# Between two attentions of a decoder: norms tile by tile in place, the bias added ahead of the attention, half a value product moved behind the last units, queries interleaved

## What was changed

- The projection bias is added to the residual rows on VectorE ahead of the first unit of the self-attention, from a copy that is loaded earlier to another place; the addition after the projection goes.
- The sum with the residual is written in place, and each tile runs through sum, statistics, power and norm by itself, between the projections of the next tiles; the transposes of the first normed tile stand before the fourth projection.
- In the last iteration one of the two value products (12 matmuls) leaves the units and stands behind the last one, between transposes; the other is spread over the last four units.
- The first query weights are loaded and split earlier, the keys and values of the first group are split between the norms.
- The fourth query tile is cut in halves with query transposes between them; the scores of the second unit come before the first unit's softmax, in spare banks; the transposes of the fourth query tile go into the first unit, and with them the split of the second group's query weights (`wq_high_parts(1, 1)`).

```diff
-        bpb = at("bpb", [P, D], F32, x3.at)
+        bpb = at("bpb", [P, D], F32, base + KEEP + (2 * B * S2 + 3 * P) * 4)
...
+        AO_BANK = (1, 0, 1, 0)
+        NEXT_BANK = (SPARE, 7)
+        TQ_BANK = (6, 4, 6, 6)
...
+            sp.dma_start(bpb[:], bp.partition_broadcast(P)).then_inc(d_bp, 16)
...
-            sp.wait_ge(kv_done, 4 * CT)
+            sp.wait_ge(kv_done, 4 * CT - 2)
 
             wq_g = wqT.rearrange("(c p) n -> p c n", p=P)
             wo_g = woT.rearrange("(h p) n -> p h n", p=P)
             sp.dma_start(stg[:], wq_g[:, :, 0:D]).then_inc(d_stg, 16)
-            sp.dma_start(bpb[:], bp.partition_broadcast(P)).then_inc(d_bp, 16)
+            sp.wait_ge(kv_done, 4 * CT)
             sp.dma_start(mk[:], amask.rearrange("(q p) n -> p q n", p=P)).then_inc(d_mk, 16)
...
-            for pair in PAIRS_OF_TILES:
-                wq_low(0, pair)
-                for t in pair:
-                    ln_power(3 * T + t)
+            pool.wait_ge(kv_done, 4 * CT)
+            wq_low(0)
...
+            ln_power(3 * T)
             keys_low(0, 0)
+            ln_power(3 * T + 1)
             keys_low(0, 1)
+            ln_power(3 * T + 2)
             values_low(0, 0)
-            query_power(0, 0)
+            ln_power(3 * T + 3)
             values_low(0, 1)
-            for t in range(1, T):
+            for t in range(T):
                 query_power(t, t % 2)
             wq_low(1)
...
+            def wq_high_half(g, n, h):
+
+                act.wait_ge(d_stg, n * 16 + 16)
+                act.wait_ge(q_done, g * T)
+                act.activation(wqh[:, 2 * h:2 * h + 2, :], stg[:, 2 * h:2 * h + 2, :], ACT.Copy).then_inc(wq_high, 1)
...
+                    wq_high_half(0, 0, 0)
+                    transposed_out(i, 7)
...
-            transposed_out(CT - 1, 7)
-
-            for t in range(T):
+            wq_high_half(0, 0, 1)
+
+            def ao_high(t):
...
-            wq_high_parts(0, 0)
-            for b in range(B):
-                keys_high(0, b)
-            for b in range(B):
-                values_high(0, b)
+            ao_high(0)
+            ao_high(1)
+            ao_high(2)
+            act.wait_ge(kv_done, 4 * CT)
+            keys_high(0, 0)
+            ao_high(3)
+            keys_high(0, 1)
             xt_high_parts(4 * T)
+            values_high(0, 0)
             xt_high_parts(4 * T + 1)
-            act.wait_ge(ln_done, 4 * T)
+            values_high(0, 1)
+            act.wait_ge(k_sum, 2 * CT)
             query_square(0, 0)
             xt_high_parts(4 * T + 2)
-            query_square(1, 1)
+            query_raw(1, 1)
             xt_high_parts(4 * T + 3)
+            query_squared(1, 1)
+            query_square(2, 0)
             query_high(0, 0)
-            query_square(2, 0)
             query_high(1, 1)
             query_square(3, 1)
             scores_exp(0, 0)
             query_high(2, 2)
-            query_high(3, 3)
-            wq_high_parts(1, 1)
...
+                    if first and u == 0:
+                        query_high(3, 3)
+                        wq_high_parts(1, 1)
...
+            dve.wait_ge(d_bp, 16)
+            for t in range(T):
+                dve.wait_ge(ln_done, 2 * T + t + 1)
+                dve.wait_ge(xt_psum, 2 * T + t + 1)
+                dve.tensor_tensor(xr[:, t, :], xr[:, t, :], bpb[:], ALU.add).then_inc(xr_biased, 1)
...
-            dve.wait_ge(d_bp, 16)
-            for t in range(T):
+            def ao_low(t):
                 dve.wait_ge(xt_high, T + t + 1)
-                dve.tensor_tensor(atl[:, :, t * P:(t + 1) * P], bank[t % 2][:].rearrange("p (c q) -> p c q", c=C),
+                dve.tensor_tensor(atl[:, :, t * P:(t + 1) * P], bank[AO_BANK[t]][:].rearrange("p (c q) -> p c q", c=C),
                                   ath[:, :, t * P:(t + 1) * P].bitcast(F32), ALU.subtract).then_inc(xt_ready, 1)
-            for pair in PAIRS_OF_TILES:
-                for t in pair:
-                    dve.wait_ge(gemm_done, 2 * T + t + 1)
-                    row_free(t, 3)
-                    mark(t, dve.tensor_tensor(yrow(t), bank[PROJ_BANK[t]][:], xr[:, t, :], ALU.add))
-                if pair[0]:
-                    xt_low_parts(4 * T)
-                    xt_low_parts(4 * T + 1)
-                for t in pair:
-                    until(t)
-                    mark(t, dve.tensor_tensor(yrow(t), yrow(t), bpb[:], ALU.add))
-                moments_of(pair, 3, yrow)
-                normalise(pair, 3, yrow)
+
+            def projected_sum(t):
+                dve.wait_ge(gemm_done, 2 * T + t + 1)
+                dve.wait_ge(xr_biased, t + 1)
+                mark(t, dve.tensor_tensor(xr[:, t, :], bank[PROJ_BANK[t]][:], xr[:, t, :], ALU.add))
+
+            ao_low(0)
+            ao_low(1)
+            projected_sum(0)
+            row_sums(0)
+            ao_low(2)
+            row_moments(0)
+            projected_sum(1)
+            row_norm(3 * T)
+            ao_low(3)
+            row_sums(1)
+            row_moments(1)
+            projected_sum(2)
+            row_norm(3 * T + 1)
+            xt_low_parts(4 * T)
+            row_sums(2)
+            row_moments(2)
+            projected_sum(3)
+            row_norm(3 * T + 2)
+            xt_low_parts(4 * T + 1)
+            row_sums(3)
+            row_moments(3)
+            row_norm(3 * T + 3)
+            xt_low_parts(4 * T + 2)
...
             query_sum(0, 0)
-            xt_low_parts(4 * T + 2)
             query_rows(0, 0)
+            xt_low_parts(4 * T + 3)
             query_sum(1, 1)
-            xt_low_parts(4 * T + 3)
+            query_rows(1, 1)
             query_low(0, 0)
-            query_rows(1, 1)
             query_sum(2, 0)
             query_low(1, 1)
+            scores_max(0, 0)
             query_rows(2, 0)
-            scores_max(0, 0)
+            probs_norm(0, 0)
             query_sum(3, 1)
-            probs_norm(0, 0)
+            scores_max(0, 1)
             query_low(2, 2)
             query_rows(3, 1)
-            query_low(3, 3)
...
-                    if more and u < 7:
+                    if first and u == 0:
+                        query_low(3, 3)
+                    elif more and u < 7:
...
-                    context_half(u // 2, (2, 3) if u % 2 else (0, 1))
+                    if not last or u < 4:
+                        context_half(u // 2, (2, 3) if u % 2 else (0, 1))
+                    elif u % 2:
+                        context_half(2, (2, 3) if u == 7 else (0, 1))
                     if u >= 2:
                         probs_values(i, u - 2)
                     elif not first:
@@ -1812,8 +1867,16 @@
                         transpose_keys(0)
                     if u in (5, 6) and not last:
                         transpose_stack(i * 2 + 2, i * 6 + u, u - 5)
-                    if u == 7:
+                    if u == 7 and not last:
                         transpose_keys(1)
+                if last:
+                    transpose_probs(i, 6)
+                    context_half(3, (0, 1))
+                    transpose_probs(i, 7)
+                    probs_values(i, 6)
+                    transpose_keys(1)
+                    context_half(3, (2, 3))
+                    probs_values(i, 7)
...
-            for u in (6, 7):
-                transpose_probs(CT - 1, u)
-            for u in (6, 7):
-                probs_values(CT - 1, u)
...
-            pe.wait_ge(v_out, 2 * CT)
             for t in range(T):
                 pe.wait_ge(xt_ready, 3 * T + t + 1)
+                if t == T - 1:
+                    pe.wait_ge(v_out, 2 * CT)
                 for c in range(C):
                     s = slice(t * P, (t + 1) * P)
                     ins = product(bank[PROJ_BANK[t]][:], ath[:, c, s], atl[:, c, s], wph[:, c], wpl[:, c],
@@ -1851,6 +1911,10 @@
                 ins.then_inc(gemm_done, 1)
                 if t + 2 < T:
                     transpose_ao(t + 2)
+                if t == 2:
+                    pe.wait_ge(xt_ready, 4 * T)
+                    transpose_ln(4, 0, 3)
+            transpose_ln(4, 1, 3)
...
-            transpose_ln(4, 0, 3)
-            transpose_ln(4, 1, 3)
             for t in range(T):
                 pe.wait_ge(xt_ready, 4 * T + t + 1)
-                query_chunk(t, t, range(C), 0)
+                if t < T - 1:
+                    query_chunk(t, t, range(C), 0)
                 if t < 2:
                     transpose_ln(4, t + 2, 3)
-                if t in (1, 2):
-                    transpose_queries(t - 1, t - 1)
+            transpose_queries(0, 0)
+            query_chunk(3, 3, (0, 1), 0)
+            transpose_queries(1, 1)
+            query_chunk(3, 3, (2, 3), 0)
             unit_scores(0, 0)
+            unit_scores(0, 1)
             transpose_queries(2, 0)
-            transpose_queries(3, 1)
 
             def pe_group(g, more):
                 first = isinstance(g, int) and g == 0
@@ -1947,10 +2016,14 @@
```

(49 more changed lines are left out.)

## The computation

```python
# fourth: x is [2, 256, 512], 32 heads of 16
out = jnp.einsum('bhqk,bkhd->bqhd', attn, v).reshape(B, S, HIDDEN)
return out @ w_proj + b_proj
...
# fifth: context [2, 512, 512], 32 query heads, 8 key/value heads of 128
q = (hidden_states @ q_proj_w.T).reshape(B, Q, NUM_HEADS, HEAD_DIM).transpose(0, 2, 1, 3)
k = (cross_attention_states @ k_proj_w.T).reshape(B, KV, NUM_KV_HEADS, HEAD_DIM).transpose(0, 2, 1, 3)
v = (cross_attention_states @ v_proj_w.T).reshape(B, KV, NUM_KV_HEADS, HEAD_DIM).transpose(0, 2, 1, 3)
q = rmsnorm(q, q_norm_w)
...
scores = jnp.einsum('bhqd,bhkd->bhqk', q, k) * scale + attention_mask
attn = jax.nn.softmax(scores.astype(jnp.float32), axis=-1).astype(q.dtype)
out = jnp.einsum('bhqk,bhkd->bhqd', attn, v)
...
x = _layernorm(x + _L1_attn_ref(...), axis=-1)
x = _layernorm(x + _L1_xattn_ref(x, ctx_4096, ...), axis=-1)
```

## The kernel as it stood

| | before |
|---|---|
| time, median of 3 | 826.06 us |
| profiled execution | 826.11 us, span 824.3 us |
| TensorE busy | 750.3 us, 91% of the span |
| VectorE busy | 629.0 us, 76% |
| ScalarE busy | 483.2 us, 59% |
| GpSimd busy | 330.7 us, 40% |
| TensorE busy from 300 to 370 us of the span | 53.7 of 70 us |
| granted clock in six of those seven stretches of 10 us | 0.66, 0.66, 1.00, 0.66, 1.00, 0.72 (300 to 360 us) |

### One profiled run, no edit

How to read it: one execution, slowest core, us unless ns; L and a number is a source line. 1 busy time by engine, 2 the same in 40 slices (tenths; PEclk the granted TensorE clock), 3 DMA queues, 4 the chain that set the end, 5 groups by cost and what they waited for, 6 DMA issues and landing times.

```text
span 824.3 us, 14850 instructions
## 1 busy us (share of the span) xinstructions
PE 750.3 (91%) x4574; PEld 613.1 (74%) x4575; DVE 629.0 (76%) x1642; ACT 483.2 (59%) x1091; POOL 330.7 (40%) x322
## 2 busy tenths in 40 slices
PE   4885979999999978879999999999999999998876
PEld 2353867777777756658888888888888888887765
DVE  3779438888888874777978978879788787888665
ACT  2752327777777853367656666566666666656410
POOL 0166755455445432524423434245224441413331
PEclk9887989999999988889999999999999999999978
DMA  8620200000000120111101110111011101020001
GB/s 309 242 103 8 108 1 9 6 15 13 13 13 13 52 90 1 52 52 52 33 20 52 51 51 0 51 51 51 2 49 51 51 0 51 9 94 27 14 0 52
DMA packets 21828, 39.36 MB, mean 48 GB/s; under 512 B 1760, under 2 KB 6368, under 8 KB 21792
## 3 DMA queue, kind: packets, MB, share of 16 engines
q1 hardware_dynamic: 21792, 38.91, 13.8%
HBM read 37.86 MB, written 1.05 MB: 47 GB/s over the span
## 4 chain that ended last, share of the span: by engine, by line
PE 64%; DVE 17%; ACT 9%; issue 7%; DMA 1%; POOL 1%; DVEq 0%; SPq 0%; POOLq 0%; ACTq 0%
PE bank L1579 16%; PE bank L1581 16%; PE bank L1580 16%; PE bank L1901 6%; ACT rowp L799 2%; DVE ptl L1419 2%; PE bank L1602 1%; PE bank L1729 1%; DVE rowp L1305 1%; PE bank L1739 1%; ACT wqh L873 1%; PE bank L1872 1%; DMA xr<-in_x 1%; ACT px L911 1%; PE bank L1754 1%
## 5 line engine op out<-in xcount | busy, mean ns | idle before, releaser
L911 ACT ACTIVATE px<-px,small 128x512 f32<-128x512 f32 x128 | 91.5, 716 | 122.0 <-DVE small L1404 122.0
L1419 DVE TENSOR_TENSOR ptl<-bank,pth 128x512 fp32r<-128x512 f32 x128 | 82.3, 683 | 8.1 <-ACT pth L917 7.0
L578 POOL TENSOR_TENSOR wol<-stg,woh 128x512 fp32r<-128x512 f32 x32 | 40.5, 1299 | 117.9 <-ACT woh L879 117.9
L1404 DVE CUSTOM_DVE_ANT_0 px<-bank,mk 128x512 f32<-128x512 f32 x128 | 82.8, 682 | 0.9 <-PE bank L1581 0.9
L593 POOL TENSOR_TENSOR small<-small,half 128x4 f32<-128x4 f32 x32 | 36.1, 1129 | 110.8 <-DVE small L1384 110.7
L1579 PE MATMUL bank<-ptl,vh 128*128 128x256 f32 x256 | 74.8, 292 | 3.4 <-issue 1.9
L799 ACT ACTIVATE rowp<-rowp,nrm 128x128 f32<-128x128 f32 (+1 forms) x128 | 57.1, 447 | 34.9 <-DVE nrm L1305 34.2
L1901 PE MATMUL bank<-cst,px 128*128 128x128 f32 x512 | 70.3, 278 | 2.2 <-DVE px L1413 2.1
L1580 PE MATMUL bank<-pth,vl 128*128 128x256 f32 x256 | 72.2, 282 | 0.0
L1581 PE MATMUL bank<-pth,vh 128*128 128x256 f32 x256 | 72.2, 282 | 0.0
L917 ACT ACTIVATE pth<-bank 128x512 fp32r<-128x512 f32 x128 | 69.5, 597 | 2.3 <-PE bank L1901 1.4
(11 more groups left out here) (259 smaller groups left out, 2220.6 us busy)
## 6 DMA issues: line engine op xcount, KB each, us to landing
stg<-in_wqT SPq DMA_DIRECT2D x8, 1024.0 KB, 5.5
stg<-in_woT SPq DMA_DIRECT2D x8, 1024.0 KB, 5.3
waraw<-in_waT SPq DMA_DIRECT2D x1, 3072.0 KB, 15.4
ctxn<-in_ctx SPq DMA_DIRECT2D x2, 1024.0 KB, 13.2
ctr<-in_ctxT SPq DMA_DIRECT2D x8, 256.0 KB, 2.7
wkraw<-in_wkT SPq DMA_DIRECT2D x1, 2048.0 KB, 7.7
wvraw<-in_wvT SPq DMA_DIRECT2D x1, 2048.0 KB, 8.0
m<-in_m0T SPq DMA_DIRECT2D x1, 1024.0 KB, 5.4
```

Of the source, the lines that this page charges most:

```text
L578: pool.tensor_tensor(wol[:, j, :], stg[:, j, :], woh[:, j, :].bitcast(F32), ALU.subtract)\
L911: act.activation(px[k][:], px[k][:], ACT.Exp, scale=-1.0, bias=xmx[:, k:k + 1], accum_out=xz[:, k:k + 1]).then_inc(s_exp, 1)
L1404: dve.tensor_tensor_reduce(px[k][:], bank[at_bank + q][:], mk[:, q, :], -1.0, 3e38, ALU.add, ALU.min, xmx[:, k:k + 1]).then_inc(s_max, 1)
L1419: dve.tensor_tensor(ptl[:, :, cols], bank[2 + q][:].rearrange("p (k q) -> p k q", q=P), pth[:, :, cols].bitcast(F32), ALU.subtract).then_i ...
```

## Forecast, written ahead of the run

TensorE was taken to be bound by waits between self-attention and cross-attention, in a chain through VectorE. Gains of 6.5, 2.4, 1.5 and 3 us, less 0.5 and 2.5, gave 10.5 us net: 815.5 us, range 810.5 to 821.0.

## Timing with the edit

Faster: a run takes 1.1% less time than it did.

The changed kernel takes 816.49 us, the median of ten runs (813.33 to 822.71); the kernel before takes 826.15 us in ten runs beside it (822.72 to 828.79). The ratio is 0.9894, with a 95% interval of 0.9862 to 0.9927: 9.7 us faster.

What follows compares the result with a forecast made beforehand.

Steps and rivals of the forecast that it cites:

- The first query tile 6.5 us earlier: Between self-attention and cross-attention: with norms tile by tile, the first query tile starts behind the fourth projection, about 6.5 us sooner.
- One tile less at the lower clock, 2.4 us: Query product before the cross-attention: one tile of matmuls fewer 0.43 us instead of 0.23 us apart, gaining 2.4 us.
- 1.5 us from the moved value product and the earlier output transposes: End of the self-attention: spreading the value product and moving the output transposes earlier gain about 1.5 us together.
- 0.5 us for the bias ahead: Start of the self-attention: four bias additions in VectorE's idle time, while GpSimd stacks the first heads, cost 0.5 us.
- 3 us in the first unit: First unit of the cross-attention: second scores ahead and one query transpose moved gain some 3 us.
- 2.5 us given back by a ScalarE stall in the third: Third unit of the cross-attention: ScalarE may stall on the second group's query weight split and loads, costing about 2.5 us.
- The way to the slower side, all product tiles at the lower clock: All eight product tiles stay at 0.43 us: six more at 2.4 us cost 14.4 us, about 830 us; slower: chance 0.04.

## Afterwards

### Why the prediction was right, and where its terms were off

The main cause of the 9.7 us is that each tile is normed while the next is projected, with GpSimd free of the weight split by then, so that the first query product follows the fourth projection without a gap. With the norms put back into pairs and all else left changed, the kernel took 822.13 us instead of 816.49, and the passage from the first output transpose to the first scores grew by 7.1 us, from 32.05 to 39.17. Of this, 0.8 us is a first projection at a lower clock, which kernels with the norms tile by tile had too, and up to 1.4 us, an estimate, a split of the keys that GpSimd ran between the two powers of a pair; 4.9 to 6.3 us are left for the order of the norms.

- **The first query tile 6.5 us earlier: right, the number in part by luck.** The stretch from the first output transpose to the first query product went from 23.23 to 16.48 us, 6.75 us less. The mechanism that was forecast, a query tile right behind the fourth projection, shows behind the first projection: from the third tile's output transposes on it is 15.28 us before and 9.91 us after, 5.4 us less, and 13.76 us with the norms in pairs. The other 1.4 us are the first projection, 7.95 us before and 6.57 us after, because more of it ran at the higher clock; the forecast did not count that, and no run shows why it did. The bias ahead has a part in the stretch: with the bias added behind the projection again the passage was about 2.3 us longer at the same clock.
- **One tile less at the lower clock, 2.4 us: right.** The stretch from the first query product to the first scores went from 18.33 to 15.57 us, at a granted clock of 1.00 instead of 0.84; with the norms in pairs it was 18.02 us at 0.83.
- **What the forecast did not name: GpSimd had to be free.** It gave the early split of the query weights no term. With that split late again and the norms tile by tile, the first tile's power of -0.5 waited behind 2.51 us of weight splitting, TensorE idled 3.24 us, the stretch to the first query product was 19.99 us and the time 820.9 us, 4.4 us above the changed kernel. The tile order and the early split gain together.
- **1.5 us from the moved value product and the earlier output transposes: wrong, the step that failed.** With the product back inside the units the kernel took 814.34 us, not more than 816.49. The move itself gives 0.5 us at most: from the scores of the fifth of the last units to the end of the last product it is 16.95 us before and 16.4 to 17.9 us with the product moved. And it costs 1.26 us behind it: between the last product and the first output transpose the changed kernel takes 2.62 us, before it took 1.36. GpSimd's early split waits for that product, so it begins just as VectorE scales the last rows, whose 0.29 us become 1.01. With the split held back until the rows are written, the stretch is 1.37 us and the kernel takes 813.04 us.
- **0.5 us for the bias ahead: mis-sized, 1.1 to 1.5 us.** The additions do fall into VectorE's idle time, but the first row maximum comes 31.71 to 32.08 instead of 30.59 us after the first key rows, as GpSimd's first stacking copy takes 0.79 instead of 0.40 us beside them. With the additions moved ahead of the stacking it is 30.60 us.
- **3 us in the first unit: right. 2.5 us given back by a ScalarE stall in the third: mis-sized, and not there.** From the first scores to the first unit's softmax transposes it is 6.57 us before and 3.76 to 3.79 us in the changed kernel and the six experiments, 2.8 us less. From there to the fourth unit's it is 18.87 us before, 20.52 us in the changed kernel and 19.46 to 19.73 us in the experiments: 0.6 to 1.65 us given back. The third unit has hardly a part in it, 6.81 us before (375.39 - 368.58) and 6.95 us after (372.87 - 365.92). It lies ahead of that unit: the query transposes that were moved into the first unit wait 2.65 us there, and behind them the changed kernel's first unit has its matmuls of 256 columns 0.21 us apart instead of 0.12. No run takes these moves back one by one.

So the sum was close partly by luck: 10.5 us were forecast and 9.7 came, with a term of 1.5 us that was a loss and a bias at two to three times its price on one side, and the faster first projection and 0.9 to 1.9 us less given back on the other. The two profiled executions do not show all of the 9.7 us: from the first key rows to the fourth unit's softmax transposes they differ by 7.72 us (284.98 and 277.26). The profiled execution of after was the second slowest of its ten, and it is longer than all six experiments in two stretches, from the first row maximum to the end of the last product (186.58 us, there 185.29 to 185.65) and behind the first scores (24.30 us, there 23.22 to 23.52). What makes up the remaining 2 us no run shows.

The way to the slower side, all product tiles at the lower clock, did not come about: one of eight is, in part, where before two were. Its price was also summed too low: from the one slow tile that the forecast left, seven more would cost 16.8 us, not the 14.4 us of six.

How far single runs are to be trusted: the first key rows, which only the load of the bias can touch, came between 89.89 and 95.61 us in the eight profiled executions. So differences of 1 us are read from stretches; the time alone does not resolve 816.01 from 816.49 us.

### What to carry to other kernels

Where a norm stands between two matrix products, run it tile by tile behind each tile's product, and put the next product's transposes of the first tile ahead of the last product; but first clear the queue of every engine that the norm's small steps pass through. Before work is moved into an engine's idle time, look at what the neighbour engine does then: VectorE's additions slowed GpSimd at the start of one attention, and GpSimd's split slowed VectorE at its end, each on the path, by 1.1 to 1.5 us and by 1.25 us. One wait that held the split back by about 1.5 us repaired the second.

### What the runs showed of the hardware that was not expected

VectorE and GpSimd lengthen each other, and even very small operations are hit: a scaling of 128x8 elements took 0.69 us beside the weight split and 0.16 us without it. An addition of 128x512 with both inputs in SBUF took 0.69 us alone, up to 1.82 us beside a split of 1.30 us, and 2.71 us beside one of 2.41 us. The other way, GpSimd's copy of 128x256 went from 0.40 to 0.79 us.
